# Unread TensorE products in the first three steps of an attention body, and one beside the transposes of every unit of the second attention

### What does this kernel compute?

```python
h = concat([tok(x), txt(x_txt, ...)], axis=1)                 # 32 batches x 93 rows x 192
h = h + attn(layernorm(h))                                    # 12 heads of 64, causal
x = layernorm(h)
...                                                           # inside the ffn block:
att = softmax(einsum("bqhd,bkhd->bhqk", q, k) * hd ** -0.5)   # 12 heads of 16, not causal
x = x + o @ proj_w + proj_b
h2 = layernorm(x)
wts, sel = top_k(h2 @ gate_w + gate_b, 2)                     # two of 8 experts a row
x = x + sum over e of cw[:, e] * (gelu(h2 @ w1[e] + b1[e]) @ w2[e] + b2[e])
```

### What was edited?

A matmul whose product nobody reads is issued at two places in the bodies. In steps 0, 1 and 2 it is 128x384 and goes to the second transpose bank; beside every unit of the second attention it is 128x192, between the wait for exp and the transposes, into the bank that these then write. It has the identity as its stationary operand and part of `wo` as the moving one, in float32. No wait and no signal is added.

```diff
+            def keep_busy(which, pairs):
+
+                pe.matmul(t_bank[which][:, 0:pairs * D], ident[:], wo[:, 0:pairs, :].rearrange("p a b -> p (a b)"), start=True, stop=True)
...
                 for step in range(b.steps):
                     if step < len(b.units):
                         scores(b, step)
+                    if step < LAG_T:
+                        keep_busy(1, 2)
                     k = step - LAG_T
                     if 0 <= k < len(b.units):
                         pe.wait_ge(s["exp_done"], b.units_before + k + 1)
                         at_least(pe, s["et_out"], b.units_before + k - 1)
+                        if b.units[k][0] == "b":
+                            keep_busy(k % 2, 1)
                         for h in range(UH):
                             ins = pe.transpose(t_bank[k % 2][0:SL, h * SL:(h + 1) * SL], score[:, k % 4, h, :], ident[0:SL, 0:SL])
```

### What did one profiled run look like?

How to read it: one execution, slowest core, us unless ns; L and a number is a source line. 1 busy time by engine, 2 the same in 40 slices (tenths; PEclk the granted TensorE clock), 3 DMA queues, 4 the chain that set the end, 5 groups by cost and what they waited for, 6 DMA issues and landing times.

```text
span 1334.7 us, 25788 instructions
## 1 busy us (share of the span) xinstructions
PE 1155.4 (87%) x8581; PEld 1049.6 (79%) x8581; DVE 741.4 (56%) x2073; ACT 472.9 (35%) x1019; POOL 440.5 (33%) x475
## 2 busy tenths in 40 slices
PE   1767999999999999999999999997952899999991
PEld 1656888988888888898798798795841799999990
DVE  4287344565565565665665665566541455555554
ACT  0433434344344244344344344342301333333330
POOL 5450212233533532632632632532622112212220
PEclk9877889699599599699699689787655999999995
DMA  8501000000000000000000000000007711111128
GB/s 180 97 24 43 10 1 9 1 4 15 19 2 18 19 2 18 18 0 18 18 0 18 18 0 10 18 2 9 19 12 195 194 35 41 39 41 39 41 80 239
DMA packets 62948, 52.26 MB, mean 39 GB/s; under 512 B 29071, under 2 KB 57220, under 8 KB 62869
## 3 DMA queue, kind: packets, MB, share of 16 engines
q1 hardware_dynamic: 42003, 35.90, 10.8%
q0 software_dynamic: 11024, 12.83, 3.7%
q10 hardware_dynamic: 9842, 2.57, 1.0%
HBM read 32.69 MB, written 18.48 MB: 38 GB/s over the span
## 4 chain that ended last, share of the span: by engine, by line
PE 78%; DVE 7%; DMA 6%; issue 4%; ACT 2%; ACTq 1%; POOL 1%; DVEq 1%; SPq 0%; POOLq 0%
PE bank L1371 13%; PE bank L1499 12%; PE s_pair L1551 9%; PE bank L1485 8%; PE bank L1563 6%; PE bank L1519 6%; PE s_pair L1417 5%; PE s_pair L1413 4%; PE bank L1462 3%; DMA y_d<-y_row,xt 2%; PE bank L1522 2%; PE bank L1468 2%; PE bank L1364 1%; PE bank L1509 1%; DVE score L1167 1%
## 5 line engine op out<-in xcount | busy, mean ns | idle before, releaser
L749 POOL TENSOR_TENSOR score<-score,smax 96x384 f32<-96x384 f32 x192 | 158.5, 827 | 278.8 <-DVE smax L1170 277.1
L1499 PE MATMUL bank<-v,eT 96*96 96x65 f32 (+1 forms) x1536 | 197.1, 275 | 0.0
L1499 PEld LDWEIGHTS bank<-v,eT 96*96 96x96 f32 x1536 | 193.2, 209 | 0.3
L917 ACT COPY eT<-bank 96x384 f32<-96x384 f32 x192 | 91.3, 475 | 228.8 <-PE bank L1485 228.7
L1551 PE MATMUL s_pair<-xT,w_now 96*128 96x128 f32 (+1 forms) x1296 | 156.5, 277 | 3.3 <-DVE w_now L484 1.8
L1551 PEld LDWEIGHTS s_pair<-xT,w_now 96*128 96x128 f32 (+1 forms) x1296 | 154.6, 194 | 3.9 <-DVE xT L1261 3.9
L803 POOL DMA_INDIRECT y_d<-y_row,xt x54 | 51.9, 961 | 242.5 <-DVE y_row L1284 242.5
L1485 PE MATMUL bank<-ident,score 96*96 96x96 f32 x768 | 127.5, 301 | 3.7 <-ACT score L921 3.7
L1563 PE MATMUL bank<-w_now,hidT 128*128 128x192 f32 x648 | 115.3, 328 | 0.0
L1170 DVE TENSOR_REDUCE smax<-score 96x4 f32<-96x384 f32 x192 | 105.5, 549 | 6.6
L921 ACT ACTIVATE score<-score 96x384 f32<-96x384 f32 x192 | 100.3, 522 | 19.7 <-POOL score L749 19.3
(11 more groups left out here) (238 smaller groups left out, 2065.6 us busy)
## 6 DMA issues: line engine op xcount, KB each, us to landing
experts_w<-in_L_ffn_w SPq DMA_DIRECT2D x16, 576.0 KB
xt<-xs_d SPq DMA_DIRECT2D x54, 97.0 KB, 1.9
r_d<-h_keep SPq DMA_DIRECT2D x8, 279.0 KB
txt_d<-txt_h SPq DMA_DIRECT2D x22, 84.0 KB, 1.7
h_in<-txt_d SPq DMA_DIRECT2D x8, 231.0 KB
last_r<-r_d SPq DMA_DIRECT2D x3, 576.0 KB, 6.7
last_ya<-y_d SPq DMA_DIRECT2D x3, 576.0 KB, 8.7
last_yb<-y_d SPq DMA_DIRECT2D x3, 576.0 KB, 7.3
```

What stands on the lines that cost most here:

```text
L749: pool.tensor_tensor(score[:, at], score[:, at], smax[:, at].unsqueeze(2).broadcast_to([SL, UH, SL]), ALU.subtract).then_inc(s["shifted"], 1)
L917: act.copy(eT[:, k % 2, :], t_bank[k % 2][0:SL, 0:UH * SL]).then_inc(s["et_out"], 1)
L1499: ins = pe.matmul(z_bank[k % 2][0:SL, h * w:(h + 1) * w], eT[:, k % 2, at * SL:(at + 1) * SL], v[:, g, u * UH + h, :], start=True, stop=True)
```

### How fast was the old version?

| what | value |
|---|---|
| median of 3 runs | 1343.18 us |
| profiled execution, own time | 1336.44 us |
| its span in the trace | 1334.7 us |
| mean granted TensorE clock | 0.85 |
| PE busy | 1155.4 us, 87% |
| VectorE busy | 741.4 us, 56% |
| ScalarE busy | 472.9 us, 35% |
| GpSimd busy | 440.5 us, 33% |
| chain that ended last | PE 78%, VectorE 7%, DMA 6%, issue 4%, ScalarE 2% |

### What did the forecast say?

TensorE was taken to bound the bodies, slowed by its halved clock. Holding the clock gives 90 us, less 23 for short products: 67 us less, 1276. Two thirds of that was taken: 1297 us, range 1262 to 1365.

### Faster or slower?

The edit cost 2.9% of the run time.

The changed kernel takes 1380.89 us (median of four runs, 1378.37 to 1390.65), the kernel before 1339.35 us over its runs beside it: a ratio of 1.0291, 95% interval 1.0242 to 1.0341. It is slower. Some executions of a kernel take over 1.5% longer than its fastest one; the medians of this document are over all executions, the ratios leave those out. The profiled execution took 1390.65 us, with a span of 1388.9 us; 54.2 us more than the span of before, so the trace shows the effect somewhat enlarged.

The account below looks back on a forecast made before the run.

Parts of the forecast that it names:

- That TensorE bounds the bodies and its low clock costs time: In the attention bodies TensorE sets the time, and some 33 us of nearly full work run at 1.2 GHz, not 2.4.
- That the 128x384 products fit the gaps of the first steps and hold the clock there: At each unit loop's opening, three long products of about 0.72 us at half clock fill 0.8 us gaps, nearly free.
- That about 10 us a body, 90 in all, come back if the clock holds, and two thirds of the net remain: Six full scattering bodies regain 60 us, three others some 10 each; of the net 67 us, two thirds were taken.
- The two items named for these 10: In a full scattering body, ninth unit's transposes near 453.5 instead of 459.9, and the projection behind them 2 us less.
- The idle pace: While GpSimd takes 2.4 us a unit, TensorE has some 1.8 us of work; idling may lower the clock in some bodies.
- That the short products cost 0.36 us each, a third of them hidden, 23 in all: The 96 short products cost 35 us at full clock; a third hide behind GpSimd, so about 23 us stay.
- The other side as the prediction put it, 1380 us: Clock falls anyway in GpSimd-paced stretches; short products cost about 5 us a body; slower by over 1% had chance 0.23.

### Why was the prediction wrong?

It forecast 1297 us, 3% faster; the kernel became 2.9% slower, 1339.35 to 1380.89 us. The main cause is the time that the 96 short products take on TensorE. With both kinds of products, and TensorE's bodies written out without a loop, the kernel took 1373.31 us; without the short ones 1329.03: 44 us, or 38 by the ratios of runs taken side by side (1.0182 and 0.9898). The long ones give back only 11 us (1340.02 without any product), and the loop, whose instructions are now fetched anew in every pass, adds 8 to 15 us to the loss.

- **That TensorE bounds the bodies and its low clock costs time: right.** With both kinds of products and GpSimd's DMAs moved out of the first eight steps the kernel took 1295.69 us, and in one trace of it the units of a full body took 57 to 58 us where the clock held and 65 to 66 where it fell.
- **That the 128x384 products fit the gaps of the first steps and hold the clock there: right.** The opening went from 3.69 to 6.00 us busy of 6 at the full clock, and with these products alone the kernel took 1329.03 us, 0.9898 of before [0.9829, 0.9967].
- **That about 10 us a body, 90 in all, come back if the clock holds, and two thirds of the net remain: this step failed first.** It took the clock as won once the opening was passed. In the body that it read, GpSimd was busy 5.4 us of 6 right behind the opening, PE waited again, and the clock fell 13 us into the units in place of 2.5; in the other five full bodies that scatter it fell 10 to 16 us in, in place of 5.3 to 5.5. What it had held was spent at GpSimd's pace of 2.4 us a unit: the ninth unit's transposes came 0.8 us sooner, where 6 had been reckoned. Without the short products the long ones made the units of the six full bodies that scatter 6.9 us shorter together, 1.2 each, not 10. (The two items named for these 10 give 8.4: transposes at 453.5 in place of 459.9, and 2 us less for the projection; and the body read was the slowest of the six, 66.9 us against 64.0 to 64.6.) The idle pace was seen, and put down as a thing of "some bodies"; it was all six full ones, and in this trace the two bodies ahead of them too, which have no DMAs of GpSimd. The Trainium skill, TensorE: Matmul & The Clock Gate, section "A second HAM failure mode: psum-queue depth-cycling", tells of a kernel whose small idle times between groups of matmuls make the clock go to and fro; the trace agrees, with single waits of 0.2 to 0.8 us ahead of the fall.
- **That the short products cost 0.36 us each, a third of them hidden, 23 in all: mis-sized; it was some 38 to 44.** They measured 0.43 us at the full clock and 0.80 at half in the trace, 50 us in all. That about a third is hidden came out in the full bodies: with the clock low for about 24 us in both, the units of a full body took 64.5 us without their twelve short products and 68.8 with them, 4.3 more, where their own time there is 6.2. In the last body with units, at half clock nearly throughout, they cost 7.7 us. That makes an estimate of 38 us for the 96; the medians make it 44, and 56 (1340.02 to 1396.38 us) where the long ones are absent. They stand behind the wait for exp and ahead of the transposes, so the wait ahead of them doesn't cover them; PE's idle time in the units of those two bodies went from 2.4 to 1.7 us, and where the rest was hidden the traces don't show. The price was read from six products in a row, where each overlaps the next.
- **Whether they also help to hold the clock, which the prediction left open: no, in the full bodies.** Alone they made the kernel 1396.38 us, with a low stretch of 30.7 to 34.1 us a body against 27.3 to 34.1.
- **What the sum left out: the length of the program.** Sixty records more in a body, and TensorE's loop is fetched anew in every pass: 66 packets in place of 38, 3.1 to 3.4 us without work at each return, and the clock at half for 6 to 7 us of the front behind it. With no product, but 64 repeated waits in the loop, the kernel before took 1356.63 us with 65 packets: 1.0108 [1.0066, 1.0151], about 14 us. With the loop taken out of the changed kernel the saving was 7.6 us by the medians (10.3 without the longest execution), some 15 by the ratios, and the stretches with the three returns took 121.1 us and not 134.6 in the traces, 13.5 less. The share in the change is some 8 to 15 us and isn't settled closer.
- **The other side as the prediction put it, 1380 us, is the measured number**, but partly by chance: it had the low stretch as long as before (in the full bodies it was 17 to 24 us and not 27 to 34) and knew nothing of the loop.

By the medians the parts are -11 for the long products, +44 for the short and +8 for the loop, +41 of the measured +41.5 us; by the ratios -13, +38 and +15. Each part is the step from one kernel to the next, so the sum had to come out and confirms nothing; only the 14 us of the longer loop and the 38 us from the bodies are measured apart.

### What carries over to other kernels?

In this kernel, work that only keeps an engine's clock up paid where it stood inside waits, and its price is read from the start of the next instruction that matters. Before paying for it, look at the stretch behind the gap that it fills: if another engine sets the pace there, the clock can fall again, and moving that engine's work can be worth more (here 77.6 us by the medians, with the products in place; without them it was not tried) than the filler (here 11 us). And in a long loop count the instructions: some 4% more in the body of a loop turned a program that stayed loaded into one that is fetched in every pass.

### What did the runs show of the hardware?

TensorE kept a loop body of 1,544 matmul and weight-load records (waits and register instructions come on top) over three passes without a fetch, and with 1,604 it fetched nine packets of 16 KB in every pass, as it did with 1,544 and 64 waits more; nothing between was seen. The fetch is hidden while the program runs straight on: with all bodies written out it fetched 57 packets, and the kernel took 1340.02 us against 1337.43, with a ratio of 0.9995 over the runs side by side. It was exposed only at the taken branch of the loop's return, by 3.1 to 3.4 us, and 3.2 to 3.6 with the added waits. The Trainium skill, Runtime: NRT & Kernel Launch, section "Instruction fetch mechanics", says that a taken branch to a target outside a window of two pages waits until its page is fetched, that fetches come in blocks of 16 KiB, 256 instructions, and that TensorE holds 2048 instructions. The wait and the size of the blocks agree with the trace. The window of two pages doesn't: it would be 512 instructions, and the loop of before, with 1,544 records of two kinds alone, was taken back three times without a fetch. The 2048 the trace can't show exactly, since it doesn't record every instruction.

The granted clock is also a matter of chance from body to body and from execution to execution. With both kinds of products and GpSimd's DMAs moved behind the first eight steps, five of the six full bodies that scatter have the same program, and in one trace one of the five stayed at 2.4 GHz up to its last 0.5 us, while four fell to 1.2 GHz some 14 us in. The executions of that kernel spread from 1282.86 to 1345.24 us, where all those of the kernel before lie between 1332.79 and 1351.88. And the second of the ten bodies, with the same products and no DMAs of GpSimd, kept 2.4 GHz through its units in the trace of the written-out kernel (57.4 us) and fell 13.7 us in in that of the changed one (65.3 us), though PE had waited for the same 0.92 us in its first 13 us in both.
